# A new order of the first microseconds in a two-layer gated linear attention kernel

**Trace summary.** One profiled execution on the slowest core, in us unless ns is written; L12 is line 12 of the kernel. 1 busy time (PEld: TensorE's weight loads), 2 busy tenths in 40 slices (PEclk: granted clock), 3 DMA queues, 4 the chain that ended last, 5 costly groups with the idle time before them and its releaser, 6 DMA issues.

```text
span 176.9 us, 7667 instructions; the slowest of 8 cores (172.9 to 176.9 us)
## 1 busy us (share of the span) xinstructions
PE 161.6 (91%) x3178; PEld 116.6 (66%) x3178; DVE 147.2 (83%) x259; ACT 138.6 (78%) x267; POOL 46.8 (26%) x46
## 2 busy tenths in 40 slices
PE   1959879999999999999999999999899989999993
PEld 1638658688777778686465778755657666765661
DVE  5675798999999998999897859978989786758963
ACT  2274899998898978878778659998898996767590
POOL 6000022222325552135521200222052063122230
PEclk9996999999999999999999999999999996999999
DMA  5934362113241344200202123001220200000101
GB/s 135 230 116 115 60 103 50 32 38 71 47 82 28 73 79 81 59 6 4 61 16 47 20 45 54 9 11 25 31 30 4 33 4 4 4 7 4 62 19 49
DMA packets 27427, 8.60 MB, mean 49 GB/s; under 512 B 24512, under 2 KB 25504, under 8 KB 27392
## 3 DMA queue, kind: packets, MB, share of 16 engines
q1 hardware_dynamic: 26800, 7.41, 20.4%
q10 hardware_dynamic: 416, 0.35, 0.9%
q0 software_dynamic: 176, 0.35, 0.8%
HBM read 2.63 MB, written 0.52 MB: 18 GB/s over the span
## 4 chain that ended last, share of the span: by engine, by line
PE 55%; ACT 16%; issue 10%; DVE 8%; DMA 6%; SPq 2%; POOL 1%; DVEq 0%; ACTq 0%; POOLq 0%
PE pAO L940 7%; DMA Whead<-in_head 5%; PE pAO L1044 5%; PE pAO L997 4%; PE pQK L892 4%; PE pQK L893 3%; PE pAO L959 3%; ACT v L449 3%; PE pC L923 2%; PE pAO L1017 2%; PE pGV L876 2%; PE pC L840 2%; PE pC L924 2%; PE pAO L1035 2%; PE pGV L886 2%
## 5 line engine op out<-in xcount | busy, mean ns | idle before, releaser
L381 POOL TENSOR_TENSOR gate_lo<-gate,gate_hi 128x512 f16<-128x512 f32 x22 | 26.4, 1201 | 90.9 <-DVE gate_hi L664 88.8
L391 POOL TENSOR_TENSOR og<-o_r,fac 128x512 f32<-128x512 f32 x14 | 17.9, 1276 | 33.3 <-ACT fac L526 17.9
L714 DVE TENSOR_TENSOR AT<-pAO,CONST 128x1024 f32<-128x1024 f32 x16 | 19.2, 1212 | 0.1
L657 DVE SCALAR_TENSOR_TENSOR gate<-pGV,gln 128x512 f32<-128x512 f32 x24 | 16.5, 686 | 2.5 <-ACT gln L459 1.9
L439 ACT ACTIVATE gexp<-pGV 128x512 f32<-128x512 f32 x24 | 14.4, 599 | 5.1 <-PE pGV L877 4.9
L721 DVE TENSOR_TENSOR AT<-pAO,CONST 128x1024 f32<-128x1024 f32 x12 | 14.6, 1220 | 3.9 <-PE pAO L997 3.7
L459 ACT ACTIVATE gln<-gcap 128x512 f32<-128x512 f32 x24 | 15.3, 636 | 2.2 <-DVE gcap L650 2.1
L892 PE MATMUL pQK<-F,Whi 128*128 128x512 f16 (+1 forms) x48 | 16.7, 351 | 0.2
L940 PE MATMUL pAO<-Qbd,ki 128*64 128x128 f32 x256 | 16.2, 276 | 0.4 <-DMA Qbd<-QI 0.3
L893 PE MATMUL pQK<-F,Wlo 128*128 128x512 f16 (+1 forms) x48 | 16.6, 347 | 0.0
L940 PEld LDWEIGHTS pAO<-Qbd,ki 128*64 128x64 f32 x256 | 13.8, 137 | 2.1 <-DMA Qbd<-QI 0.8
(11 more groups left out here) (161 smaller groups left out, 420.4 us busy)
## 6 DMA issues: line engine op xcount, KB each, us to landing
Qbd<-QI SPq DMA_DIRECT2D x28, 64.0 KB, 2.0
X<-in_x SPq DMA_DIRECT2D x4, 260.0 KB, 6.6
F<-U0hi SPq DMA_DIRECT2D x14, 64.0 KB, 2.5
F<-U0lo SPq DMA_DIRECT2D x14, 64.0 KB, 2.6
XRES<-in_xres SPq DMA_DIRECT2D x1, 512.0 KB, 4.3
F<-U SPq DMA_DIRECT2D x16, 32.0 KB, 2.1
F<-UL SPq DMA_DIRECT2D x12, 32.0 KB, 2.1
CONST<-in_const SPq DMA_DIRECT2D x1, 336.0 KB, 8.3
```

Of the source, the lines that this page charges most:

```text
L381: nc.gpsimd.tensor_tensor(gate_lo[kh % 2][:], gate[kh % 2][:], gate_hi[kh % 2][:], ALU.subtract).then_inc(gate_lo_ready, 1)
L391: nc.gpsimd.tensor_tensor(og[:, g % PG, :], o_r[g % 2][:], fac[:], ALU.mult).then_inc(og_ready, 1)
L657: nc.vector.scalar_tensor_tensor(gate[kh % 2][:], pGV[:, 0], -1.0 / UW, gln[kh % 2][:], ALU.mult, ALU.max).then_inc(gate_ready, 1)
L714: nc.vector.tensor_tensor(to[:].rearrange("p (a w q) -> p a w q", w=2, q=OWN), pA[:, x, :].rearrange("p (a q) -> p a q", q=OWN).unsqueeze( ...
```

**Timings so far.**

| what | before |
| --- | --- |
| time, median of 2 runs | 179.69 us (179.65 to 179.73) |
| the profiled execution's own time | 178.73 us |
| its span on the slowest core (core 5) | 176.9 us |
| spans of all cores | 172.9 to 176.9 us |
| PE (TensorE matmul) busy | 161.6 us, 91% |
| DVE (VectorE) busy | 147.2 us, 83% |
| ACT (ScalarE) busy | 138.6 us, 78% |
| POOL (GpSimd) busy | 46.8 us, 26% |

**Reference program.**

```python
u = ln4d(x, gamma, beta)                      # over the 32 channels
f = unfold(u)                                 # 2 neighbours -> 64 features
q, k, v, r = f@Wq * Dk**-0.5, f@Wk, f@Wv, f@Wr
gk = log_sigmoid(f @ Wg1 @ Wg2) / 32          # a gate for each token and key feature
gc = cumsum(gk) within chunks of 32 tokens
S  = running state; o = (q*exp(gc)) . S  +  causal part inside the chunk
o  = rmsnorm(o) * gn * r * sigmoid(r)
y  = deconv1d(o @ Wo, ct_w) + ct_b + x        # 2 taps
```

**Change tried.** The second layer's weights are issued by GpSimd once the last piece of `x` has landed, and `xres` once those weights have landed. TensorE issues eight unused matmuls ahead of the first mean, eight more behind the first layer's gate weight and six (before: three) behind chunk 2's mean; the three behind `project_q(0)` go, and the second layer's `multiply_gate` and `multiply_head` move there. VectorE zeroes the second `Qbd` tile behind `center(1)` rather than ahead of `center(0)`, normalises chunk 0 ahead of the weights' split, and chunk 1 behind `copy_lo(0)`. ScalarE takes `exp_x(1)` behind `copy_hi(0)`, and `split_hi(1)` behind `gate_exp(0)`.

```diff
@@ sync
             load_x(2)
             load_x(3)
-            sp.wait_ge(x_in[3], DMA)
+            sp.wait_ge(w_in[1]["head"], DMA)
             sp.dma_start(XRES[:, :], xres).then_inc(xres_in, DMA)
             load_group(1); load_group(2); load_group(3)
@@ gpsimd
             nc.gpsimd.memset(U1all[:, :, :, 0:1], 0.0).then_inc(zeroed, 1)
+            pool.wait_ge(x_in[3], DMA)
             load_weights(1, pool)
@@ scalar
-            square_x(0); square_x(1); log_x(0); exp_x(0); log_x(1); exp_x(1); split_hi(0); copy_hi(0); split_hi(1)
-            gate_exp(0); square_x(2); gate_log(0); copy_hi(1); log_x(2); gate_exp(1); exp_x(2); gate_log(1); decay_exp_q(0)
+            square_x(0); square_x(1); log_x(0); exp_x(0); log_x(1); split_hi(0); copy_hi(0); exp_x(1); gate_exp(0)
+            split_hi(1); gate_log(0); square_x(2); copy_hi(1); log_x(2); gate_exp(1); exp_x(2); gate_log(1); decay_exp_q(0)
@@ vector
+            def zero_q(m):
+                nc.vector.memset(Qbd[m][:], 0.0).then_inc(q_zeroed, 1)
+
...
-            for m in range(2):
-                nc.vector.memset(Qbd[m][:], 0.0).then_inc(q_zeroed, 1)
-            center(0); prepare_norm(0); center(1); copy_gate_weight(0, pC); weights_hi(0); weights_lo(0); norm_x(0); norm_x(1)
-            split_lo(0); prepare_norm(1); copy_lo(0); center(2); split_lo(1); cap_gate(0); copy_lo(1); max_gate(0)
-            prepare_head(0, pHead[0]); split_gate_hi(0); prepare_sums(0); copy_gate_weight(1, pO); split_gate_lo(0)
+            nc.vector.memset(Qbd[0][:], 0.0).then_inc(q_zeroed, 1)
+            center(0); prepare_norm(0); center(1); zero_q(1); copy_gate_weight(0, pC); norm_x(0); weights_hi(0); weights_lo(0)
+            split_lo(0); copy_lo(0); norm_x(1); center(2); cap_gate(0); split_lo(1); max_gate(0); copy_lo(1); split_gate_hi(0)
+            prepare_head(0, pHead[0]); prepare_sums(0); prepare_norm(1); copy_gate_weight(1, pO); split_gate_lo(0)
@@ tensor
             pe.wait_ge(ones_ready, 1 + PG)
+            keep_clock(8, pC)
             pe.wait_ge(x_in[0], DMA)
             mean_x(0)
             pe.wait_ge(x_in[1], DMA)
-            mean_x(1); var_x(0); multiply_gate(0, pC); var_x(1); multiply_head(0, pHead[0]); multiply_head(1, pHead[1])
+            mean_x(1); var_x(0); multiply_gate(0, pC); var_x(1)
             pe.wait_ge(wraw_ready[0], 1)
-            keep_clock(2, pC); multiply_gate(1, pO); keep_clock(2, pC)
+            keep_clock(8, pC); multiply_head(0, pHead[0])
             pe.wait_ge(x_in[2], DMA)
             pe.wait_ge(xln_ready, 1)
-            mean_x(2); keep_clock(3, pC)
+            mean_x(2); keep_clock(6, pC)
             pe.wait_ge(w_ready[0], 1)
             project_z(0); project_v(0)
             pe.wait_ge(xln_ready, 2)
-            project_k(0); var_x(2); project_q(0); keep_clock(3, pC); project_z(1)
+            project_k(0); var_x(2); project_q(0); multiply_gate(1, pO); multiply_head(1, pHead[1]); project_z(1)
```

**Effect.** New time over old: 1.0116, so slower.

The changed kernel takes 181.57 us (median of 11 runs) against 179.64 us (10 runs of the kernel before): ratio 1.0116, with a 95% interval of 1.0064 to 1.0169. It is slower by about 2 us.

A forecast was written before the change was run, and what follows sets the result against it. With TensorE nearly always busy from about 30 us, the opening's earlier handover counts: 2 to 2.7 us saved on core 5, 0 to 0.4 on undisturbed cores, but core 6 limits the gain to some 1 us: 178.6 us, between 177.0 and 180.1.

The forecast's parts named there:

- 0.73 us is given back: ScalarE in the opening: split_hi(1), ahead of gate_exp(0) at 14.21, now runs behind it; costs 0.73 us of the gain.
- The wait for the second layer's head weight: TensorE opening: core 5 waited until 12.45; without this project_z(0) comes 3.4 us earlier there, 1.1 us on undisturbed cores.
- The group loads, now behind xres: Opening: tokens of group 1 leave later, behind split_lo(1) and xres, taking another part of the gain; no separate size given.
- The loss of clock in the opening: TensorE, core 5: six unused passes at the lower clock took 1.44 us, against 0.83 on core 0; change keeps TensorE busy.
- another core's later loss: Core 6 ends at 176.1 with a clock loss the opening does not touch, so time falls by some 1 us only.
- The way to the other side: Opening: eight leading dummies at lower clock end at 5.1 us, delaying chunk 0 and later group loads a microsecond: 180.6 us.

**Why the prediction was wrong.**

The forecast was 178.6 us, a gain of 1 us; measured were 181.57 us, a loss of 1.2%.

The main cause of the loss is that chunk 1's work, put behind the first gate, went into a chain that had no room for it. On ScalarE, split_hi(1) and gate_log(0) now stand ahead of square_x(2). TensorE, in order, has the variance of chunk 2 ahead of the second gate projection, so it idles 1.47 us on every core, and then multiplies the second layer's weights there too. VectorE has split_lo(1) and the small work on those weights between the first and the third gate. From the first exp of the gate to the third this takes 8.91 us instead of 7.16, and 10.3 to 10.4 on three of the eight cores, where the clock fell in addition. With chunk 1's split and chunk 2's square back in their old order and the weight products ahead of the variance, and everything else of the change kept, the stretch took 7.07 us, no core lost clock there, and the time was 0.9979 (0.9930 to 1.0027) of the kernel before. The moves beyond ScalarE's order were made together, so the share of each stays open.

Step by step:

- *Of what the opening gains, 0.73 us is given back: split_hi(1) moves behind the first gate exp on ScalarE, which is busy without a gap.* This is the step that failed. The cost was taken as the duration of the instruction that moved, on the engine that it moved on; it was 1.75 us on five cores and 3.1 to 3.2 on three. The reading behind it was wrong too: ScalarE has a gap just where split_hi(1) stood. Before the change it idles between split_hi(1) and the first exp of the gate on all eight cores, 0.24 to 3.13 us; on core 0:

```profile
15.81 0.60 ACT L439 ACTIVATE gexp<-pGV 128x512 f32<-128x512 f32 x1 [0.87 <-PE pGV L877]
```

So split_hi(1) cost nothing there, and behind the gate it stands in the chain. From the first to the second exp a core that keeps its clock takes 5.04 us instead of 3.69: ScalarE's own work grew by about 0.6 us, near the 0.73 of the forecast, but it also idles 0.85 us for TensorE, which had waited for square_x(2) and then multiplied the second layer's weights. From the second to the third exp another 0.41 is lost; TensorE waits 1.1 us there for VectorE's part of the gate (`gate_lo`), 0.4 before. With ScalarE's order alone put back, 1.13 of the 1.75 came back, and the time was 1.0073 (1.0034 to 1.0111) of before.
- *The wait for the second layer's head weight goes, and core 5 gains 3.4 us up to the first gate projection, the other, undisturbed cores 1.1 us.* The wait went. Core 5 itself began its first exp of the gate at 15.38 instead of 18.27. On the others the gain was mis-sized: the median over cores is 15.86 instead of 16.00. The tokens lay in `F` at 13.5 to 14.6 us (13.4 forecast), but the first gate projection began only at 14.7 to 16.1 (14.2 forecast), on every core 1.2 to 1.5 us behind its tokens, because the six unused matmuls (dummies) behind chunk 2's mean stand between. What it would be worth to take only these out of the changed kernel was not tried.
- *The group loads, now behind xres, take another part.* They did not in this stretch: with them left late and chunk 1 put back, it was as short as before (7.07 against 7.16 us).
- *The loss of clock in the opening goes, and another core's later loss bounds the gain.* The loss of clock did not go, it moved. Before, one core showed it between 13 and 17.6 us (0.63); after, three cores between 20 and 30 us, behind the idle 1.47 us, at 0.66 of full clock. That mixes the two levels of 1.2 and 2.4 GHz: in each microsecond from 21 to 27 us core 7 reads 0.50, and the same f16 matmul takes 0.22 us in the timeline at 16 us and 0.31 us at 21 us. The Trainium skill says in "TensorE: Matmul & The Clock Gate", Part 1, that one sees two states of the clock gate, 1.2 GHz at half rate and 2.4 GHz at full rate. The trace agrees: core 7 reads 0.50 there and 1.00 from 30 to 40 us. With ScalarE's old order alone put back the wait fell to 0.33 us on all eight cores and no core lost clock there, so the wait and the loss go together in these runs; with the order of the change kept and each run of eight dummies made of two wide ones, the wait stayed and three cores lost the clock again, a fourth in part. Why these cores and not the others, which wait as long, is open. The later loss of core 6 did not bound the time: in the profiled execution after the change no core shows one from 140 to 175 us. The metric is the slowest of eight cores, so one core that loses its clock is enough.
- *The way to the other side: the leading dummies stay at the lower clock and delay everything by a microsecond, 180.6 us.* The direction was right and the mechanism wrong. The dummies did end at 5.0 to 5.4 us at half rate, and the first mean began about a microsecond later than before (5.0 to 5.2 us instead of 3.8 to 4.5). But with dummies of one column in their place, in the kernel with chunk 1 put back, chunk 0's tokens lay in `F` no sooner (13.99 to 14.65 us, with the long ones 13.56 to 14.65), the first exp of the gate came no earlier (16.09 us both times) and the time was 1.0023 (0.9985 to 1.0062) of before, against 0.9979 with them. That 180.6 is nearer to the measured time than the forecast is luck.

Not foreseen was that the extra instructions themselves move pauses about. Twelve unused matmuls of one column added to the kernel before lengthened one late stretch from 6.48 to 7.55 us and shortened an earlier one from 10.07 to 9.28 us; the time was 0.9961 (0.9922 to 0.9999) of before, so this is not the cause of the loss. Why the earlier stretch gains was not found out; TensorE waits there for a DMA of `Qbd` before the change (0.7 us on core 2, 0.4 on core 0, none on core 4), and nothing more was shown.

**What to carry to other kernels.**

The price of moving an instruction on one engine is not its duration alone: look first whether it stood in a gap, then follow each instruction that it delays to the engine that takes its work in order, and see what stands behind the wait there. On a chip whose slowest core counts, a wait of a microsecond and a half on TensorE can cost twice, once as idle time and once as lost clock. And when a change adds instructions, look for pauses far behind it and take them out of the comparison by a kernel that adds the same number of instructions and nothing else.

**What the runs showed of the hardware.**

The granted clock of the records does not tell of the start: it reads 1.00 in the first 10 us of core 7 after the change, while the first mean's row (two passes of 260 columns) takes 1.07 us there and 0.60 us on core 1.

TensorE can pause in a dense block of small matmuls, at a place that follows the number of instructions ahead of it and with nothing awaited that the profile shows. The page of the changed kernel lists, in its section on DMA queues (packets, MB, share of 16 engines), the transfers that bring instructions:

```profile
q8 instruction: 25, 0.41, 1.1%
```

That is about 16 KB a packet. The pauses came at the same matmul on different cores (behind the 56th of 64 of one block, the 51st of another), lasted 0.3 to 1.1 us in the early block and 0.5 to 1.7 us in the late one, went from there when 24 matmul passes and 24 weight loads were taken out, and came in the kernel before when as many were put in. That TensorE runs out of instructions there, where a packet of them ends, is argued from this, not seen: on core 2 of the changed kernel a packet lands from 132.5 to 133.7 us and the pause runs from 134.4 to 134.9, but most of the 25 packets have no pause behind them. The Trainium skill says in "Runtime: NRT & Kernel Launch", Instruction fetch mechanics, that instructions come in blocks of 16 KiB and that crossing a block is "mostly hidden". The trace agrees on the size of a block. If the pauses are such crossings, the measurement decides on the hiding, and here it was not hidden: the stretch from exp 21 to exp 22 of the gate (counted from 0) is 6.48 us with one number of instructions ahead of it and 7.55 us with the other.
